# First stage of a two-layer block: one stacked tile for queries and keys, projections three items ahead, constants in another order

**Trace summary.** How to read it: one execution, slowest core, us unless ns; L and a number is a source line. 1 busy time by engine, 2 the same in 40 slices (tenths; PEclk the granted TensorE clock), 3 DMA queues, 4 the chain that set the end, 5 groups by cost and what they waited for, 6 DMA issues and landing times. The chain is left out here.

```text
span 1485.0 us, 31369 instructions
## 1 busy us (share of the span) xinstructions
PE 1149.4 (77%) x9497; PEld 891.4 (60%) x9568; DVE 910.2 (61%) x2405; ACT 557.9 (38%) x1306; POOL 497.0 (33%) x972
## 2 busy tenths in 40 slices
PE   3568787859995443343899999999999599995997
PEld 2456655536663222121899898898989366663665
DVE  2348677447775999996344444444444377774886
ACT  2335344426663221121333323323323056663554
POOL 5248667533332222212222322332332223331332
PEclk7889899969998766665999999999999699997999
DMA  5675544334442411001000100100100234431111
GB/s 143 164 188 161 147 127 129 107 111 124 126 127 63 80 32 32 28 21 57 26 23 29 36 21 28 35 21 25 35 22 19 79 104 127 127 96 51 50 46 47
DMA packets 149004, 111.85 MB, mean 75 GB/s; under 512 B 19408, under 2 KB 135424, under 8 KB 148928
## 3 DMA queue, kind: packets, MB, share of 16 engines
q1 hardware_dynamic: 135616, 100.02, 23.7%
q10 hardware_dynamic: 11344, 8.72, 2.3%
q0 software_dynamic: 1968, 2.16, 0.9%
HBM read 68.91 MB, written 31.52 MB: 68 GB/s over the span
## 5 line engine op out<-in xcount | busy, mean ns | idle before, releaser
L388 DVE TENSOR_REDUCE ca_nm<-ca_p_s 128x2 f32<-128x512 f32 x256 | 170.4, 685 | 78.1 <-PE ca_p_s L296 71.4
L522 ACT ACTIVATE ca_pt<-ca_p_e 128x512 f32<-128x512 f32 x256 | 151.9, 597 | 87.6 <-PE ca_p_e L318 86.1
L296 PE MATMUL ca_p_s<-ca_ks,ca_qs 96*128 96x256 bf16 x512 | 103.4, 287 | 40.3 <-DMA ca_ks<-k_stack 36.1
L316 PE MATMUL ca_p_e<-ca_qs,ca_ks 96*128 96x256 bf16 x512 | 129.8, 279 | 0.2
L318 PE MATMUL ca_p_e<-ca_mt,row_of 96*128 96x256 bf16 x512 | 128.5, 277 | 0.0
L2047 ACT ACTIVATE la_pq<-la_p_s,la_nm 128x128 f32<-128x128 f32 x256 | 73.0, 368 | 106.3 <-DVE la_nm L2087 106.3
L1880 PE MATMUL la_p_f<-la_qt,q_w 128*128 128x128 f32 x512 | 101.4, 280 | 12.5 <-ACT la_lt L2028 11.3
L1538 PE MATMUL mx_p_i<-identb,mx_qi 128*128 128x128 bf16 x128 | 19.2, 304 | 107.9 <-POOL mx_qi L1389 107.9
L1022 DVE TENSOR_REDUCE sa_nm<-sa_p_s 128x4 f32<-128x512 f32 x64 | 44.0, 687 | 94.2 <-PE sa_p_s L886 94.2
L1881 PE MATMUL la_p_f<-la_qt,q_w 128*128 128x128 f32 x512 | 99.0, 275 | 0.0
L1880 PEld LDWEIGHTS la_p_f<-la_qt,q_w 128*128 128x128 f32 x512 | 77.6, 192 | 16.3 <-ACT la_lt L2028 16.3
(11 more groups left out here) (282 smaller groups left out, 3052.6 us busy)
## 6 DMA issues: line engine op xcount, KB each, us to landing
ca_qs<-q_stack SPq DMA_DIRECT2D x64, 192.0 KB, 2.9
ca_ks<-k_stack SPq DMA_DIRECT2D x64, 192.0 KB, 3.2
sa_qs<-sa_qkp SPq DMA_DIRECT2D x96, 64.0 KB, 2.5
sa_ks<-sa_qkp SPq DMA_DIRECT2D x96, 64.0 KB, 2.5
ca_ct<-in_ctx_t SPq DMA_DIRECT2D x32, 128.0 KB, 3.0
ca_xr<-x_state SPq DMA_DIRECT2D x32, 128.0 KB, 2.1
x_state<-ca_xn SPq DMA_DIRECT2D x32, 128.0 KB, 2.6
k_stack<-sa_cxp SPq DMA_DIRECT2D x16, 192.0 KB, 2.5
```

The source lines that it names most:

```text
L296: last = pe.matmul(p_s[h % 2][:, qc, :], QS[u][:, h, 128 * qc:128 * qc + 128], KS[u][:, h, :], start=True, stop=True)
L316: pe.matmul(p_e[h % 2][:, kc, :], KS[u][:, h, 128 * kc:128 * kc + 128], QS[u][:, h, :], start=True, stop=False)
L388: dve.tensor_reduce(NM[u][:, h, :], p_s[h % 2][:, :, :], AX.X, ALU.max, negate=True).then_inc(max_done, 1)
L522: act.activation(PT[h // 4][:, h % 4, :, :], p_e[h % 2][:, :, :], ACT.Exp, scale=SCALE).then_inc(exp_done, 1)
```

**Starting point.**

| what | before |
| --- | --- |
| median of 3 runs | 1479.52 us (1469.63 to 1482.34) |
| profiled execution, its own time | 1486.8 us |
| its span | 1485.0 us |
| TensorE matmuls busy | 1149.4 us, 77% |
| VectorE busy | 910.2 us, 61% |
| ScalarE busy | 557.9 us, 38% |
| GpSimd busy | 497.0 us, 33% |
| scores' maxima of the first stage (L1022) | 64, started between 25.2 and 285.1 us |
| sa_qs<-sa_qkp and sa_ks<-sa_qkp | 96 transfers each, of 64.0 KB |

**Computes.**

```python
def _L0_attn_ref(X, Wq, bq, Wk, bk, Wv, bv, Wo, bo):
    B, S, D = X.shape                      # 16, 128, 256; 16 heads of 16
    scale = 1.0 / np.sqrt(np.sqrt(D // H))
    Q = (X @ Wq.T + bq).reshape(B, S, H, d_head) * scale
    K = (X @ Wk.T + bk).reshape(B, S, H, d_head) * scale
    V = (X @ Wv.T + bv).reshape(B, S, H, d_head)
    scores = jnp.einsum('bqhd,bkhd->bhqk', Q, K)
    causal = jnp.tril(jnp.ones((S, S), bool))
    scores = jnp.where(causal[None, None], scores, -jnp.inf)
    attn = jax.nn.softmax(scores.astype(jnp.float32), axis=-1)
    out = jnp.einsum('bhqk,bkhd->bqhd', attn, V).reshape(B, S, D)
    return out @ Wo.T + bo
x = _layernorm(x + _L0_attn_ref(x, ...), axis=-1)
```

**Change tried.** Queries and keys of an item are placed by six transfers of 128 KB in place of twelve of 64 KB, into one tile QKS whose halves are QS and KS. The projection, bias and high part of an item's queries and keys run in the step three items ahead of it, the remaining parts and the values in the step two ahead; within a step they stand in other groups. In the prologue row_of is built before the first splits, the clearing of q_w moves from GpSimd to VectorE, and a third projection goes ahead of the first scores. Weight loads for later stages are spread over steps 0 to 7, and the weight chunks stand in one list. SyncE stores the context's parts after the older item's results. The core of the diff (the functions that take the list's numbers n and m in place of b are cut):

```diff
@@ -552,7 +552,7 @@
         pool.dma_start(to[:, :, :], source.rearrange("(c p) o -> p c o", p=128)).then_inc(sh.experts_loaded, 16)
 
 
-CONSTANTS, EARLY, MASKS_SET = 17, 12, 10
+CONSTANTS, EARLY, MASKS_SET = 16, 12, 10
 
...
         select(pool, sh.row_of[32 * p:32 * p + 16, :, :], ALU.not_equal, 1.0, [[-1, 16], [0, 128]], 1).then_inc(const_set, 1)
         pool.wait_ge(const_set, EARLY + 2 + p)
-    pool.memset(sh.q_w[:, :, :, :], 0.0).then_inc(const_set, 1)
-    pool.wait_ge(const_set, CONSTANTS)
 
 
...
@@ -586,10 +584,11 @@
                               channel_multiplier=channel)
 
 
-ABSORB_AT = (2, 3, 4, 5, 8, 9, 12, 13)
-TURN_AT = (6, 7, 10, 11, 14, 15)
-PLACE_AT = (2, 3, 4, 5)
-ABSORB_LOADS = 10
+WEIGHTS_AT = ((3, "absorb", 0), (4, "absorb", 1), (5, "absorb", 2), (6, "turn", 0), (7, "turn", 1), (8, "absorb", 3),
+              (9, "absorb", 4), (10, "turn", 2), (11, "turn", 3), (12, "absorb", 5), (13, "absorb", 6), (13, "absorb", 7),
+              (14, "turn", 4), (15, "turn", 5))
+PLACE_AT = (3, 4, 5, 6)
+IN_LOADS, OUT_LOADS = 6, 4
 LATENT, ROPE, NOPE, V_HEAD, Q_LORA = 64, 64, 128, 128, 192
...
@@ -616,7 +615,7 @@
         CX = [sb(f"cx{u}", [128, D], F32) for u in range(2)]
         QK = sb("qk", [128, 2, D], F32)
         QKR = sb("qkr", [128, 2, D], F32)
-        QKP = [sb(f"qkp{u}", [128, 3, 2, D], BF16) for u in range(2)]
+        QKP = [sb(f"qkp{u}", [128, 2, 3, D], BF16) for u in range(2)]
         CXR = sb("cxr", [128, D], F32)
         CXP = [sb(f"cxp{u}", [128, 3, D], BF16) for u in range(2)]
...
@@ -632,8 +631,9 @@
 
         WO = sb("wo", [128, KC, D], F32)
         BO = sb("bo", [128, D], F32)
-        QS = [sb(f"qs{v}", [STACK, 8, D], BF16) for v in range(3)]
-        KS = [sb(f"ks{v}", [STACK, 8, D], BF16) for v in range(3)]
+        QKS = [sb(f"qks{v}", [STACK, 8, 2, D], BF16) for v in range(3)]
+        QS = [tile[:, :, 0, :] for tile in QKS]
+        KS = [tile[:, :, 1, :] for tile in QKS]
         VA = [sb(f"va{v}", [128, 16, 32], F32) for v in range(3)]
         XR = [sb(f"xr{u}", [S, D], F32) for u in range(2)]
...
@@ -707,25 +707,28 @@
         xn_stored = [sem(f"xn_stored{u}") for u in range(2)]
         block = ctx.enter_context(nc.Block())
         STORES = 1 + STACK_STORES
-        STACK_LOADS = 16 * 2 * NT
+        STACK_LOADS = 16 * NT
         K_STORES = 16 * STACK_STORES
 
-        def chunks_before(b):
-
-            return sum(1 for at in ABSORB_AT + TURN_AT if at < b)
+        def weights_before(b):
+
+            return sum(1 for at, _, _ in WEIGHTS_AT if at < b)
 
         def uses_before_front(f):
 
-            return f + chunks_before(f - 2)
-
-        def uses_before_chunk(b):
-
-            return min(b + 3, B) + chunks_before(b)
+            return f + weights_before(f - 3)
+
+        def uses_before_weights(n):
+
+            return min(WEIGHTS_AT[n][0] + 4, B) + n
 
         def later(b):
             return b + 1 < B
 
         def front(b):
+            return b + 3 < B
+
+        def values_of(b):
             return b + 2 < B
 
...
@@ -743,13 +746,13 @@
                     sp.wait_ge(c_rest, f + 1)
                     load_cx(f + 2)
 
-            def place(f, part):
-
+            def place(f, lowest):
+
+                both = QKP[f % 2][:, :, :, :].rearrange("p n t c -> p (n t) c")
                 for t in range(NT):
-                    if Q_TERMS[t] == part:
-                        sp.dma_start(QS[f % 3][HD * t:HD * t + HD, :, :], QKP[f % 2][:, part, 0, :]).then_inc(stack_loaded[f % 3], 16)
-                    if K_TERMS[t] == part:
-                        sp.dma_start(KS[f % 3][HD * t:HD * t + HD, :, :], QKP[f % 2][:, part, 1, :]).then_inc(stack_loaded[f % 3], 16)
+                    q, k = Q_TERMS[t], 3 + K_TERMS[t]
+                    if max(q, k - 3) == lowest:
+                        sp.dma_start(QKS[f % 3][HD * t:HD * t + HD, :, :, :], both[:, q:k + 1:k - q, :]).then_inc(stack_loaded[f % 3], 16)
 
             def stacks(f):
...
@@ -785,10 +788,12 @@
                 rows = sh.mask_rows[n].rearrange("(h r) k -> r h k", h=8)
                 for copy in range(4):
                     sp.dma_start(mask[:, copy, :], rows).then_inc(mask_loaded, 16)
-            for f in range(2):
-                stacks(f)
-                load_more(f)
-                store_k(f)
+            stacks(0)
+            load_more(0)
+            stacks(1)
+            store_k(0)
+            load_more(1)
+            store_k(1)
 
             def store(b):
...
@@ -800,12 +805,13 @@
                 if later(b):
                     wait(sp, xb_done, b)
                     sp.dma_start(XR[(b + 1) % 2][:, :], x_in[b + 1]).then_inc(xr_loaded[(b + 1) % 2], 16)
-                if front(b):
+                if values_of(b):
                     stacks(b + 2)
                     load_more(b + 2)
-                    store_k(b + 2)
                 if b >= 2:
                     store(b - 2)
+                if values_of(b):
+                    store_k(b + 2)
 
             for b in range(B):
...
@@ -844,11 +850,13 @@
                     last = pe.matmul(p_v, XT[f % 2][:, c, :], W[2][:, c, :], start=(c == 0), stop=(c == KC - 1))
                 last.then_inc(v_ready, 1)
 
-            def absorb(b):
-
-                m = ABSORB_AT.index(b)
-                pe.wait_ge(absorb_loaded, 16 * ABSORB_LOADS)
-                pe.wait_ge(x_free, uses_before_chunk(b))
+            def absorb(n, m):
+
+                if m == 0:
+                    pe.wait_ge(in_loaded, 16 * IN_LOADS)
+                if m == 4:
+                    pe.wait_ge(out_w_loaded, 16 * OUT_LOADS)
+                pe.wait_ge(x_free, uses_before_weights(n))
                 if m < 4:
                     half, c = m // 2, m % 2
...
@@ -941,9 +948,11 @@
                     last = pe.matmul(p_t[:, D:2 * D], AT[:, c, :], WO[:, c, :], start=(c == 0), stop=(c == KC - 1))
                 last.then_inc(ret_ready, 1)
 
-            for f in range(2):
-                queries_keys(f)
-                values(f)
+            queries_keys(0)
+            values(0)
+            queries_keys(1)
+            values(1)
+            queries_keys(2)
             pe.wait_ge(const_set, EARLY)
             pe.wait_ge(mask_loaded, 16 * 8)
...
@@ -961,23 +970,24 @@
                     shifted(b, g)
                     if later(b):
                         scores(b + 1, g)
-                    if g == 0 and front(b):
-                        queries_keys(b + 2)
                     if g == 1 and b:
                         turn_out(b - 1)
                     if g == 2 and b:
                         turn_heads(b - 1)
                     if g:
                         weigh(b, g - 1)
+                    if g == 1 and values_of(b):
+                        values(b + 2)
                     if g == 2 and front(b):
-                        values(b + 2)
+                        queries_keys(b + 3)
                     if g == 3 and b:
                         project(b - 1)
                 weigh(b, G - 1)
-                if b in ABSORB_AT:
-                    absorb(b)
-                if b in TURN_AT:
-                    turn_weights(b)
+                for n, (at, kind, m) in enumerate(WEIGHTS_AT):
+                    if at == b and kind == "absorb":
+                        absorb(n, m)
+                    if at == b and kind == "turn":
+                        turn_weights(n, m)
 
             for b in range(B):
...
                 dve.tensor_scalar(XN[b % 2][:, :], Y[:, :], MV[:, 0:1], RS[:, 1:2], ALU.subtract,
                                   ALU.mult).then_inc(xn_done, 1)
 
+            dve.memset(sh.q_w[:, :, :, :], 0.0).then_inc(cleared, 1)
             dve.wait_ge(qkv_loaded, 16 * 6)
             for f in range(2):
...
@@ -1072,10 +1083,11 @@
                         normalise(b - 2)
                     if g == 1 and b:
                         divide(b - 1)
-                    if g == 1 and front(b):
+                    if g == 1 and values_of(b):
+                        bias_values(b + 2)
+                    if g == 2 and values_of(b):
                         context_rest(b + 2)
-                    if g == 2 and front(b):
-                        bias_values(b + 2)
+                    if g == 3 and values_of(b):
                         context_low(b + 2)
                     if g == 3 and b:
...
 
             def query_key_low(f):
                 pool.wait_ge(qk_mid, f + 1)
-                pool.tensor_tensor(QKP[f % 2][:, 2, :, :], QKR[:, :, :], QKP[f % 2][:, 1, :, :], ALU.subtract).then_inc(qk_lo, 1)
+                pool.tensor_tensor(QKP[f % 2][:, :, 2, :], QKR[:, :, :], QKP[f % 2][:, :, 1, :], ALU.subtract).then_inc(qk_lo, 1)
 
             def scale(t):
...
@@ -1148,24 +1160,23 @@
                 pool.memset(VA[v][:, :, HD:HD + 1], 1.0).then_inc(const_ready, 1)
                 pool.memset(VA[v][:, :, HD + 1:32], 0.0).then_inc(const_ready, 1)
             pool.wait_ge(const_ready, 7)
```

(107 more changed lines are left out.)

**Estimate beforehand.** TensorE was taken to pace the first stage's loop, stopping for late inputs, with VectorE the next limit. Stops 42 + values 7 + clock 8 + start 8 - bias 16 - VectorE 10 = 39 us saved: 1441 us, range 1422 to 1461.

**Effect.** The kernel now needs 2.8% less time.

The changed kernel takes 1438.84 us (median of 3 runs, 1438.2 to 1440.75) against 1479.52 us before: ratio 0.9722, 95% interval 0.9683 to 0.9761, so 2.8% faster. The profiled execution took 1438.84 us with a span of 1437.1 us, 47.9 us less than the span of before. The profiled execution of before was itself 7 us above its median, so the times read from the two traces add up to 47.9 us and not to the 40.7 us between the medians.

A forecast was written before the change was run, and what follows sets the result against it.

The forecast's parts named there:

- main step: First stage, scores' mask product L883: nearly all of TensorE's 41.9 us stop for the stacked tiles should go.
- the start: Prologue: row_of in GpSimd's idle time, q_w cleared by VectorE, first scores staying near 24 us; 8 us saved.
- both terms against the gain: First stage: ScalarE's bias group behind the last exponential, 16 us, and VectorE as next limit, some 10 us.
- Landing a step ahead: First-stage loop: with projections an item earlier and six transfers, the stacks land about a step ahead of use.
- Values biased one group earlier: Maximum's transpose in the first stage: about half of its 14.3 us waits for biased values given back, 7 us.
- The clock: TensorE in the first stage: fewer stops raise the granted clock (0.83 with stops, 1.00 dense), saving 8 us.
- ScalarE's later bias: Step's end: 1.12 us bias group behind the last exponential, TensorE's weight chunk waiting about 1.2 us in 13 steps; 16 us lost.
- the strongest way to the other side: Each step's end: bias chain, weight chunk and ScalarE's copies turn serial, 60 us lost: 1489 us; slower by over 1% 0.03.
- VectorE as the next limit: First-stage loop: VectorE, busy 16.27 of 20 us in a quantising stretch, becomes next limit and takes back some 10 us.

**Why the prediction was right.**

The prediction was 1441 us, 1422 to 1461; 1438.84 us was measured. Its main step held: TensorE's stop for the stacked tiles went. Three other parts did not: the tiles do not land a step ahead, the start did not gain in the way that was said, and both terms against the gain, 26 us together, failed. That the total is within 3 us is in part luck, as waits that the prediction had not named grew by nearly the same 24 us.

**The main cause** is that queries and keys are projected, biased and split one item earlier, so that their transfers have landed when the scores are due. TensorE's stop for them fell from 41.9 to 1.6 us. With only this step taken back, the kernel took 1511.88 us and the stop was 74.8 us. Merging the transfers was not the cause: alone it made the kernel before 0.4% slower (1486.79 us); a transfer of twice the size landed after 4.5 us in place of 2.5. With twelve transfers in the changed kernel it still took 1446.66 us, 35 us less than its kernel before. Half as many transfers saved some 8 us only on top of the step ahead. The effects do not add: the merge costs 5 us in the one loop and saves 8 in the other, and taking the step back costs 73 us, more than the whole gain. The step ahead alone in the kernel before was not run.

**Landing a step ahead:** this did not come true. The last transfer of an item landed 0 to 2.3 us before it was wanted, in steps of about 12.5 us. The projection is made a step earlier, but the transfers of an item still take 9 to 13 us from the first issue to the last landing (the last eleven items). The stop is gone with almost nothing to spare. That twelve transfers cost time here, with 7.6 us of stops in place of 1.2, fits with it.

**Values biased one group earlier, 7 us:** right in size. Putting them back cost 5 to 8 us. But the lost time showed up as TensorE's wait for the normalised heads (16.0 against 5.3 us) and not as the old wait for the values (14.3 us before, none in the changed kernel); VectorE does both, in order.

**The clock, 8 us:** right in size. TensorE's projections of queries and keys took 2.3 us an item in place of 2.9 in the loop, some 7 us over eleven items, with a mean clock of 0.96 after and 0.91 before. The Trainium skill, page "TensorE: Matmul & The Clock Gate", Part 1, describes the clock as gated by how busy TensorE is. The trace agrees: 0.91 from 180 to 200 us before, with TensorE busy 15.36 of 20 us, and 1.00 after, with 19.34.

**The start, 8 us:** the reasoning failed in part. The prediction had the first scores stay near 24 us; the first maxima slid from 25.2 to 29.5 us, as the third projection waited 7.3 us for its input. It had 8 us of GpSimd's work out of the way bring the first transpose of the maxima forward by as much; it came only 2.6 us earlier. Building the constants in the old order still cost 8.6 us (1447.46 us): 3.3 us at that transpose, 5.4 us at the second copy of an output, and the rest in the loop. TensorE ran at a mean clock of 0.69 instead of 1.00 around that transpose, which can explain the growth; that is argued, as the kernel with less work for VectorE had 0.84 there and lost nothing at the end.

**ScalarE's later bias, 16 us against:** this term failed, and with it the strongest way to the other side, which made a serial chain of 60 us of it. In the changed kernel TensorE's weight chunks waited for the bias for under 1 us in all. The rows of the changed kernel's trace for the two products with loaded weights (L864, then L870; the third kind, L881, has none) give TensorE's idle us before them and how often:

```profile
ACT sa_qk L1204: 0.6, 3
```

```profile
ACT sa_qk L1204: 0.2, 1
```

While ScalarE takes the last exponential and the bias, TensorE has the output projection and the last weighting still to do (1.13 and 0.43 us), which the prediction left out.

**VectorE as the next limit, 10 us against:** not borne out. VectorE was indeed nearly full in the new loop (19.09 of 20 us from 180 us on), but with 10.8 us of its work left out the time stayed at 1440.82 us. What limits the loop now is open between two that no run tells apart: TensorE's own work (busy 145.9 of 160 us) and the transfers, which land just in time with the DMA engines 0.93 busy.

**What the prediction did not name:** TensorE's waits for the normalised heads grew from 0.9 to 10.7 us, those for GpSimd's parts of the maxima from 0 to 3.4 us, and those for ScalarE's copy of an output from 3.2 to 13.7 us, 10.4 us of it in one wait while ScalarE was held issuing weight loads. These 24 us stand where the prediction had 26 us for two other reasons. Spreading those loads gained nothing: with the loads at their old steps the kernel took 1439.91 us.

**What to carry to other kernels.**

When an in-order engine stops for data that is made in the step before its use, give the producer a whole step more before making its transfers fewer: a merged transfer can land later, and on the critical path that cancelled here what its issues saved (4.5 against 2.5 us to landing, 1486.79 against 1481.37 us in all). Then read how long before its use the data lands: here it was 0 to 2.3 us, though the producer runs a whole step earlier. Test parts of such a change in the loop they will live in, as the merge cost 5 us in one loop and saved 8 in the other. And do not take a busy share as proof of the next limit: lighten that engine and see whether the time moves.

**What the hardware showed beyond expectation.**

A transfer within the core from 128 partitions to 16 took 2.5 us to landing with 64 KB, and 4.5 us (merged tile alone) to 4.9 us (changed kernel) with 128 KB, while its issue stayed near 0.6 us. With the merge alone the DMA engines' busy share from 80 to 288 us rose from 0.53 to 0.71 at the same 144 GB/s; in the changed kernel's shorter loop it was 0.93 at 183 GB/s, and with twelve transfers there 0.63 at 173 GB/s (80 to 240 us).

ScalarE can be held by the issue of a load: behind two weight loads of 1536 and 512 KB, the issue of one of 0.5 KB took 6.65 us in the changed kernel, while the three behind it took 0.48 to 0.60 us:

```profile
63.58 6.65 ACTq L1233 DMA_DIRECT2D sa_aln<-in_q_ln  x1
```

With the quantisation narrowed to 64 of 512 columns, VectorE's operation on 64 columns that took 1.01 us ended within 0.1 us of GpSimd's operation beside it (199.96 + 1.01 and 199.85 + 1.04 us); at its fastest the same operation took 0.224 us. The Trainium skill, page "SBUF — State Buffer", section "SBUF: two separate sides", says that VectorE and GpSimd share a pair of ports that one of them holds for its whole instruction, and counts an operation of VectorE with two inputs in SBUF among those that need it when GpSimd's reads SBUF. The trace agrees: both operations read two tiles in SBUF.
